# Ten looked-up tables instead of eight in a recommendation tower, and group products in two parts

**Profile.** One profiled execution on the slowest core, in us unless ns is written; L12 is line 12 of the kernel. 1 busy time (PEld: TensorE's weight loads), 2 busy tenths in 40 slices (PEclk: granted clock), 3 DMA queues, 4 the chain that ended last, 5 costly groups with the idle time before them and its releaser, 6 DMA issues.

```text
span 406.9 us, 14068 instructions
## 1 busy us (share of the span) xinstructions
PE 327.1 (80%) x6073; PEld 306.7 (75%) x6073; DVE 236.1 (58%) x718; ACT 141.6 (35%) x302; POOL 285.7 (70%) x295
## 2 busy tenths in 40 slices
PE   0767559874899898989899679996799898988787
PEld 0757449763798798879889578885798797888787
DVE  5898578752188545955396516863178635911323
ACT  2255512430322533163324314161332624162422
POOL 5777787777777777777777777777777777777000
PEclk9998969987899988998999989998889989998989
DMA  6997617332354235332454135332354234441000
GB/s 175 256 222 206 202 36 174 90 116 53 106 138 135 55 93 135 93 114 55 119 137 126 48 91 132 91 122 53 92 143 118 82 88 100 124 122 48 21 3 1
DMA packets 39675, 43.90 MB, mean 108 GB/s; under 512 B 26709, under 2 KB 31086, under 8 KB 39615
## 3 DMA queue, kind: packets, MB, share of 16 engines
q1 hardware_dynamic: 30399, 24.12, 22.1%
q0 software_dynamic: 9216, 18.89, 18.1%
HBM read 38.13 MB, written 4.85 MB: 106 GB/s over the span
## 4 chain that ended last, share of the span: by engine, by line
PE 34%; POOL 31%; DVE 17%; issue 14%; DMA 3%; ACT 0%; POOLq 0%
POOL emb L361 31%; DVE onehot L805 15%; PE misc_ps L474 12%; PE hot_ps L391 6%; PE turn_ps L410 5%; PE dots_ps L430 4%; PE hot_ps L430 3%; DMA emb<-tbl,index 2%; PE misc_ps L527 1%; DVE h_lo L784 1%; PE hot_ps L474 1%; PE turn_ps L474 1%; PE dots_ps L474 1%; DMA index<-ids_tiles 0%; PE misc_ps L452 0%
## 5 line engine op out<-in xcount | busy, mean ns | idle before, releaser
L361 POOL DMA_INDIRECT emb<-tbl,index x288 | 284.9, 989 | 89.3 <-issue 86.3
L805 DVE TENSOR_SCALAR onehot<-ids_cast,row_id 125x256 fp32r<-125x256 int32 x512 | 160.5, 381 | 19.9 <-PE hot_ps L391 17.0
L391 PE MATMUL hot_ps<-onehot,hot_hi 125*128 125x256 f32 x512 | 133.7, 299 | 23.3 <-DVE hot_lo L784 16.8
L391 PE MATMUL hot_ps<-onehot,hot_lo 125*128 125x256 f32 x512 | 129.3, 290 | 0.0
L391 PEld LDWEIGHTS hot_ps<-onehot,hot_hi 125*128 125x128 f32 x512 | 102.3, 200 | 29.2 <-issue 20.3
L391 PEld LDWEIGHTS hot_ps<-onehot,hot_lo 125*128 125x128 f32 x512 | 102.4, 200 | 0.0
L410 PE MATMUL turn_ps<-ident,emb 128*128 128x128 f32 x288 | 47.3, 304 | 23.1 <-DMA emb<-tbl,index 14.7
L649 ACT ACTIVATE embT_all<-hot_ps 128x256 f32<-128x256 f32 x64 | 28.2, 524 | 94.5 <-PE hot_ps L391 90.7
L410 PEld LDWEIGHTS turn_ps<-ident,emb 128*128 128x128 f32 x288 | 36.6, 157 | 27.3 <-DMA emb<-tbl,index 16.0
L649 ACT ACTIVATE embT_all<-turn_ps 128x512 f32<-128x512 f32 (+1 forms) x64 | 39.4, 653 | 37.9 <-PE turn_ps L410 37.7
L430 PE MATMUL dots_ps<-embT_all 128*32 128x26 f32 x2048 | 31.9, 200 | 23.2 <-issue 22.4
(11 more groups left out here) (112 smaller groups left out, 350.9 us busy)
## 6 DMA issues: line engine op xcount, KB each, us to landing
ids_cast<-ids_hot SPq DMA_DIRECT2D x9, 640.0 KB
spill<-dots SPq DMA_DIRECT2D x28, 169.0 KB
emb<-tbl,index POOLq DMA_INDIRECT x288, 2.6
ids_cast<-ids_hot SPq DMA_DIRECT2D x8, 384.0 KB
dots<-tbl SPq DMA_DIRECT2D x3, 448.0 KB
pairs_all<-tbl SPq DMA_DIRECT2D x3, 448.0 KB
dense<-dense_t SPq DMA_DIRECT2D x9, 128.0 KB, 2.8
h<-tbl SPq DMA_DIRECT2D x2, 448.0 KB
```

The costliest lines, as they stand in the source:

```text
L361: pool.indirect_dma_start(emb[:, t, n * D:(n + 1) * D], None, tables[table], bass.IndirectOffsetOnAxis(index[:, t, table:table + 1], 0)).t ...
L391: mm = nc.tensor.matmul(out, part[:, c * D:(c + 1) * D], onehot[0:HOT_K, unit, c, :], start=(c == 0 and part is high), stop=(c == HOT_CH - ...
L805: out = nc.vector.tensor_scalar(onehot[0:HOT_K, n % UNITS, c, :], ids, row_id[0:HOT_K, c:c + 1], None, ALU.is_equal)
```

**Timings so far.**

- measured time, median of 3 runs (lowest to highest): 411.31 us (405.24 to 412.25)
- the profiled execution: its time / its span: 408.88 us / 406.9 us
- mean granted clock of TensorE, of full speed: 0.929
- busy: TensorE matmuls: 327.1 us, 80%
- busy: VectorE / ScalarE: 236.1 us, 58% / 141.6 us, 35%
- busy: GpSimd: 285.7 us, 70%
- chain that ended last: TensorE / GpSimd / VectorE / issue: 34% / 31% / 17% / 14%
- one-hot chunks (line 805): 512: 160.5 us busy
- transposes of gathered rows (line 410): 288: 47.3 us busy

**Computes.**

```python
e = stack([tbl_0[ids[:, 0]], ..., tbl_25[ids[:, 25]]], axis=1)   # 2048 x 26 x 128
sd = einsum('bfd,bd->bf', e, dense)
ss = einsum('bfd,bgd->bfg', e, e)
z = concatenate([dense, sd, ss[:, iu, ju]], axis=1)              # iu, ju: 325 pairs f < g
h = concatenate([z, dense], axis=1)                              # 2048 x 607
h = maximum(h @ W_top1 + b_top1, 0)                              # 512
h = maximum(h @ W_top2 + b_top2, 0)                              # 256
y = h @ W_top3
```

**Modification.** Tables 23 and 24 (1,250 rows, as 10 chunks of 125) are kept in SBUF as well, and from half 1 on they are looked up and not gathered. The one-hot buffer, three tables of 8 chunks, becomes a ring of 22 chunks. `gram` takes a function that is called between its second and third bank: for tile 0 the last three quarters of the second part of layer 2, for tile 1 the last quarter of layer 1. The rows in `embT` stand 27 apart and not 32. VectorE's `h1_lo_out` moves behind the half's one-hot chunks. At the end, parts of layer 1 and layer 3 change places, and other banks are used. The scratch of dynamic DMAs is set to 4,096 bytes.

```diff
+BIG_CH = 10
+BIG = [23, 24]
+GATHERED = [t for t in range(TABLES) if t not in HOT + BIG]
+ORDER = GATHERED + BIG + HOT
+CHUNKS = [HOT_CH] * NH + [BIG_CH] * NB
+LOOKED = (8, 10, 10, 10, 10, 10, 10, 10)
+RING = 22
...
+def row_groups(k):
+    count = TABLES - LOOKED[k]
+    first = [list(range(a, a + 4)) for a in range(0, 12, 4)]
+    return first + ([list(range(12, 16)), list(range(16, 18))] if count == NG else [[12, 13], [14, 15]])
...
+        embT = sb("embT", [D, 2, JT * SPG * SLOTS + 6])
+        onehot = sb("onehot", [128, RING, HALF], f32r)
...
+            def look_up(out, high, low, at, count):
+                for c in range(count):
+                    for side, part in enumerate((high, low)):
+                        mm = nc.tensor.matmul(out, part[:, c * D:(c + 1) * D], onehot[0:HOT_K, (at + c) % RING, :],
+                                              start=(c == 0 and side == 0), stop=(c == count - 1 and side == 1))
...
-            def gram(k, t):
+            def gram(k, t, between=None):
...
                 for b in range(GB):
+                    if b == GB // 2 and between:
+                        between()
...
-                gram(k, 0)
+                gram(k, 0, None if p < 0 else lambda: layer2(p, 1, 1, M1))
...
+                gram(k, 1, None if last else lambda: layer1(q, M1 - 1))
...
+            def one_hots(first, last):
+                for chunk in range(first, last):
+                    k = max(i for i in range(NHALF) if chunks_before(i) <= chunk)
+                    i = table_of(chunk) - tables_before(k)
+                    c = chunk - chunks_before(k, i)
+                    old = chunk - RING
+                    if old == 0 or (old > 0 and table_of(old) != table_of(old - 1)):
+                        dve.wait_ge(hot_done, table_of(old) + 1)
...
+            def one_hots_rest(k):
+                one_hots(chunks_before(k) + RING, chunks_before(k + 1))
...
             def half(k):
                 q, p, last = k - 1, k - 2, k == NHALF - 1
+                one_hots_rest(k)
+                if k == 1:
+                    split(W2)
                 if p >= 0:
-                    h1_lo_out(p, 0)
-                    h1_lo_out(p, 1)
-                one_hot_again(k, UNITS)
-                if p >= 0:
-                    h1_lo_out(p, 2)
-                    h1_lo_out(p, 3)
-                for n in range(UNITS + 1, NH):
-                    one_hot_again(k, n)
+                    for i in range(M1):
+                        h1_lo_out(p, i)
                 dense_rows(k)
...
-    nc = _bacc.Bacc("TRN2", target_bir_lowering=False, num_devices=1)
+    nc = _bacc.Bacc("TRN2", target_bir_lowering=False, num_devices=1, dynamic_dma_scratch_size=4096)
```

More of the change, by code:

```diff
@@ L50, with group_of, group_rows_through, tables_before @@
 HOT = [6, 8, 10, 11, 17, 19, 21, 25]
[L51 to L55, removed]
+BIG_CH = 10
+BIG = [23, 24]
+GATHERED = [t for t in range(TABLES) if t not in HOT + BIG]
+ORDER = GATHERED + BIG + HOT
+NB, NH = len(BIG), len(HOT)
+NG = len(GATHERED) + NB
+LOOK = HOT + BIG
+CHUNKS = [HOT_CH] * NH + [BIG_CH] * NB
+LOOKED = (8, 10, 10, 10, 10, 10, 10, 10)
+RING = 22
+EARLY = 3
+def row_groups(k):
+    count = TABLES - LOOKED[k]
+    first = [list(range(a, a + 4)) for a in range(0, 12, 4)]
+    return first + ([list(range(12, 16)), list(range(16, 18))] if count == NG else [[12, 13], [14, 15]])
+def group_of(k, n):
+    return next(g for g, rows in enumerate(row_groups(k)) if n in rows)
+def group_rows_through(k, g):
+    return sum(len(row_groups(i)[g]) for i in range(k + 1))
+def tables_before(k):
+    return sum(LOOKED[:k])
+def copies_before(k):
+    return tables_before(k) // 2
+def chunks_before(k, i=0):
+    return sum(sum(CHUNKS[:n]) for n in LOOKED[:k]) + sum(CHUNKS[:i])
+def table_of(chunk):
+    k = max(i for i in range(NHALF) if chunks_before(i) <= chunk)
+    return tables_before(k) + max(i for i in range(LOOKED[k]) if chunks_before(k, i) <= chunk)
+GR = (NG + 3) // 4
 GPB = 8
 GB = JT // GPB
-UNITS = 3
-HB = (NH + 1) // 2
 TURNS = "a" * GR + "avavavav"[:GR]
@@ L197, in build @@
         end_full, end_v, end_a, end_hi, end_lo = (sem(f"end_{x}") for x in ("full", "v", "a", "hi", "lo"))
-        END_BACK = misc_ps + turn_ps
-        END_PAIR, END_LAYER1 = misc_ps, [ps[:, 0:HALF] for ps in hot_ps + dots_ps]
+        END_BACK = turn_ps + dots_ps
+        END_PAIR, END_LAYER1 = turn_ps, [ps[:, 0:HALF] for ps in (*hot_ps, misc_ps[1], dots_ps[0])]
         END_LAYER2, END_LAYER3 = [ps[:, 0:HALF] for ps in turn_ps], misc_ps[0]
         END_H1, END_H2, END_Y = 2, 5, 6
-        DOTS_PS = hot_ps + dots_ps
+        DOTS_PS = [hot_ps + dots_ps] * (2 * NHALF - 1) + [dots_ps + turn_ps]
         block = ctx.enter_context(nc.Block())
         def rows(slot, first, count):
-            return embT[:, slot, :, :, first:first + count]
+            v = embT[:, slot, 0:JT * SPG * SLOTS].rearrange("d (j s r) -> d j s r", j=JT, s=SPG)
+            return v[:, :, :, first:first + count]
         def dots_part(t, b, side):
@@ L214, in dots_part, with dots_bank @@
             return dots[64 * side:64 * side + 64, :, at:at + GPB]
-        def dots_bank(b, side):
-            v = DOTS_PS[b % 4][64 * side:64 * side + 64, 0:GPB * 32].rearrange("p (g c) -> p c g", g=GPB)
+        def dots_bank(tile, b, side):
+            v = DOTS_PS[tile][b % 4][64 * side:64 * side + 64, 0:GPB * 32].rearrange("p (g c) -> p c g", g=GPB)
             return v[:, 0:COLS, :]
         jobs = [(n % RAW, HOT_K, HOT_CH * D, hot_hi[:, n, :], hot_lo[:, n, :]) for n in range(NH)]
-        jobs.append((2, 128, M1 * H2, w2_hi[:, :], w2_lo[:, :]))
+        jobs.append((0, HOT_K, BIG_CH * D, big_hi[:, 0, :], big_lo[:, 0, :]))
+        part = BIG_CH // 2 * D
+        jobs.append((2, HOT_K, part, big_hi[:, 1, 0:part], big_lo[:, 1, 0:part]))
         jobs.append((1, 128, 2 * H1, w1p_hi[:, 0:2 * H1], w1p_lo[:, 0:2 * H1]))
+        jobs.append((2, HOT_K, part, big_hi[:, 1, part:], big_lo[:, 1, part:]))
         jobs.append((2, FK[2], H1, w1p_hi[0:FK[2], 2 * H1:3 * H1], w1p_lo[0:FK[2], 2 * H1:3 * H1]))
         jobs.append((1, 128, H1, w1d_hi[:, :], w1d_lo[:, :]))
-        TJ, NJ, FOLD = NH, len(jobs), len(jobs) - 1
+        jobs.append((2, 128, M1 * H2, w2_hi[:, :], w2_lo[:, :]))
+        BIG_A, BIG_B0, W1P, BIG_B1, W1P_LAST, FOLD, W2 = range(NH, NH + 7)
+        TJ, NJ = NH, len(jobs)
+        TABLE_JOBS = [*range(NH), BIG_A, BIG_B0, BIG_B1]
+        NEEDS = [*range(NH), BIG_A, BIG_B1]
         def landed(slot, through):
-            return sum(32 if j < TJ else 16 for j in range(through + 1) if jobs[j][0] == slot)
+            return sum(32 if j in TABLE_JOBS else 16 for j in range(through + 1) if jobs[j][0] == slot)
         def staged(eng, j):
@@ L242, in load_cast @@
             def load_cast(part, half, first=0):
-                a, b = (first * HALF, UNITS * HALF) if part == 0 else (UNITS * HALF, NH * HALF)
+                a, b = (first * HALF, EARLY * HALF) if part == 0 else (EARLY * HALF, (NH + NB) * HALF)
                 src = ids_hot[bass.ds(half, 1), a:b]
@@ L253, in _ @@
             sources = [tables[t].rearrange("(p c) d -> p (c d)", c=HOT_CH) for t in HOT]
-            sources.append(w2.rearrange("(a p) n -> p a n", p=128))
+            big = [tables[t].rearrange("(p c) d -> p (c d)", c=BIG_CH) for t in BIG]
+            sources += [big[0], big[1][:, 0:part]]
             sources.append(w1_pairs[0:256, :].rearrange("(a p) n -> p a n", a=2))
+            sources.append(big[1][:, part:])
             sources.append(w1_pairs[256:, :])
             sources.append(w1_dense.rearrange("(a p) n -> p a n", a=2))
+            sources.append(w2.rearrange("(a p) n -> p a n", p=128))
             def load_job(j):
@@ L290, in _ @@
             load_job(7)
-            sp.wait_ge(onehot_ready, UNITS)
+            load_job(BIG_A)
+            load_job(BIG_B0)
+            sp.wait_ge(onehot_ready, EARLY)
             load_cast(0, 1)
@@ L295, in _ @@
             sp.dma_start(b2s[:, :], b2).then_inc(s_consts, 16)
-            for j in range(TJ, NJ):
+            for j in range(W1P, NJ):
                 load_job(j)
@@ L354, in gather @@
             def gather(k, t):
-                if k is not None:
+                if k:
                     pool.wait_ge(index_ready[t], k)
@@ L359, in gather @@
                 pool.nop(nofuse=True)
-                for n, table in enumerate(GATHERED):
+                for n, table in enumerate(ORDER[:TABLES - LOOKED[k]]):
                     pool.indirect_dma_start(
                         emb[:, t, n * D:(n + 1) * D], None, tables[table],
-                        bass.IndirectOffsetOnAxis(index[:, t, table:table + 1], 0)).then_inc(gathered[t][n // 4], 16)
+                        bass.IndirectOffsetOnAxis(index[:, t, table:table + 1], 0)).then_inc(gathered[t][group_of(k, n)], 16)
             for t in range(2):
-                gather(None, t)
+                gather(0, t)
             for k in range(1, NHALF):
```

(197 more changed lines are left out.)

44 lines of the change are left out of this document (18 added, 26 removed).

**After the run.** Slower: a run takes 4.3% more time than it did.

| | before | after |
|---|---|---|
| median | 411.38 us (10 runs) | 426.74 us (10 runs) |
| lowest to highest | 405.24 to 414.08 us | 423.21 to 432.56 us |
| ratio, 95% interval | | 1.0434 (1.0372 to 1.0495) |
| profiled execution: span | 406.9 us | 425.8 us |
| mean granted clock of TensorE | 0.929 | 0.972 |

The ratio is taken from the fast runs alone, those within 1.5% of the fastest of their kernel; the two medians, over all runs, stand at 1.037.

A forecast was written before the change was run, and what follows sets the result against it. GpSimd's gathers and TensorE fed by VectorE's one-hot tiles were both taken as nearly the bound. Look-up's +45 us and the start's 2, less savings of 14.7, 17, 4.6, 5 and 2, gave about +3 us: 414 us, range 400 to 424.

The forecast's parts named there:

- GpSimd would stop binding: GpSimd's gathers in seven halves: 28 fewer take 36 us off, leaving about 42 us a half, no longer the bound.
- the waits and the lower clock after them: TensorE: gather waits vanish, -14.7 us; matmuls slowed by a lower granted clock after those waits, about -5 us.
- VectorE would pace the look-up, +6.4 us a half: Look-up stage: VectorE makes 62 one-hot chunks after the first table, not 40; +45 us in seven halves.
- its way to the other side: Look-up: more one-hot overlap, TensorE's pace, 4 us a half, about 397 us; chance 0.2 for faster by over 2%.
- The failed step: Group products on TensorE: products put between fill unexplained stops of 1.4 us each, some 1.2 us in 14 places, -17 us.
- Transposes, the end and the start: 28 transposes at 0.16 us, -4.6 us; end reordered, -2 us; new tables' loads and splits at the start, some 2 us.

**Why it came out slower than predicted.**

The main cause of the slower time is the look-up of two more tables on an engine that was already setting the pace there: VectorE makes one-hot tiles at 0.31 us each (62 in 19.20 us), TensorE uses one in 0.24 us, and the look-up grew from 18.0 to 24.5 us in each of halves 2 to 6, by 6.8 us in half 7 and by 11.1 in half 1, some 51 us in all. Everything else together gave back some 32 us, and the profiled span went from 406.9 to 425.8 us. With the two tables gathered again and the rest of the change kept, the kernel took 406.6 us in place of 426.7.

- **GpSimd would stop binding.** Right. After the change it waited 47.1 us for indices, and TensorE's waits for gathered rows fell from 14.7 to 2.8 us. In halves 2 to 6 they stood, 8.5 us in all, in the stage of layer 3, the transposes of tile 1 and layer 1. With the group products in one piece, so that layer 1 is whole in this stage as before the change, it went from 12.6 to 9.4 us a half, 16 us in five halves. In half 1, where the other 6.2 us of them stood, all that follows the look-up went from 33.6 to 23.3 us. The forecast gave 19.7 us to the waits and the lower clock after them (of which 5 us was an estimate with no row to it), somewhat less than came back.
- **VectorE would pace the look-up, +6.4 us a half.** Right in mechanism, and in size for halves 2 to 7: the traces show +6.5 us as a mean of halves 2 to 6. Half 1 was 4.7 us dearer than forecast; VectorE waited there 3.2 us for the ids. That it is VectorE and not TensorE's 40 more products was shown by writing only half of each tile's columns from half 1 on (the other columns keep what stood there, so that half of the looked-up rows are wrong): 399.9 us, the look-up at 20.7 us, VectorE waiting for TensorE. The forecast had named this as its way to the other side, 397 us and 4 us a half if the stage went at TensorE's pace; the stage then grew by 2.7 us. At that pace the ten tables were a gain (399.9 us against 411.4).
- **The failed step: "the products put between should fill" the stops in the group products, "some 1.2 us in 14 places, -17".** With the products put back in one piece the kernel took 429.6 us, only 2.8 us more than with them parted. The step assumed that whatever is put between takes the place of a stop and leaves nothing behind where it was. In tile 0 the nine products of layer 2 had covered ScalarE's copy of the last transposed rows; moved away, they left TensorE idle there for 0.57 us a half (this wait rose by 3.6 us in all). In tile 1 some stops of up to 2.4 us came in the first part, ahead of the products. So the stops shrank by 6.7 us in all, from 22.4 to 15.7, and the new wait took back more than half of it. With the products parted but the two tables gathered, the stops were still 21.4 us. The stops come at fixed places in TensorE's instruction stream and not in the tile, as the last section shows, so that, once the stream is changed, what is put in the middle of a tile meets one only by chance. These 14 us that did not come are as much as the whole miss of 12.7 us (414 forecast, 426.7 measured). The other misses about cancel: the look-up took some 5 us more than forecast, nearly all in half 1, and the waits for gathers, the start and the end gave back about as much more.
- **Transposes, the end and the start.** 28 fewer transposes saved about 0.12 us each where they run in a row (8 in 0.93 us), 3.3 us, not 4.6: the forecast had taken the busy time of pipelined matmuls. What follows the start of the last half grew by only 2.4 us (66.5 to 68.9) in spite of 6.8 us more look-up. The start did not delay the rest: half 2 begins at 111.2 us, where it was 111.5, since what half 1 lost in its look-up it gained in the waits behind it. The terms of the sum add up to 3.7 us and not to 3, which changes nothing.

The Trainium skill says in "VectorE: DVE Perf Modes", section "The TRN2 errata — SBUF-src ops pay a fixed extra latency per instruction", that an operation from SBUF pays a fixed cost per instruction and not a factor. The traces agree: a tile of 256 columns took 0.31 us in a row (62 in 19.20 us) and one of 128 columns 0.21 to 0.22 us (8 in 1.67 us, 16 in 3.58 us), so that half the columns is far from half the time.

**What to carry to other kernels.**

Before work is moved off the engine that is issuing without a break, look at how long the others really stand still for it: here 36 us of gathers went away, and TensorE had stood still for 14.7 us of them. Price the moved work on the slowest engine of the stage that it enters, here 20 tiles at VectorE's 0.31 us and not at TensorE's 0.24. And when instructions are moved into a gap, ask what they were covering in their old place, and whether the gap will still be there when the stream of instructions has changed.

**What the runs showed that was not expected.**

TensorE stops within the group products for 0.5 to 2.2 us while the profile shows no wait, once in each 256 such products in the kernel before. These stops are not at a fixed place in a tile: with the instruction stream changed, they came in the first part, the second part or in layer 3. They are at a fixed place in the stream. Numbered through all records of TensorE (matmuls, weight loads and its sequencer's), the 18 stops of 0.45 us or more for which the trace of the kernel before shows no wait (16 in group products, two in layer 1) come at place 194 to 196 of a block of 256, every one, and so do 13 of 14 in the changed kernel. The exception, 0.6 us in half 0, comes behind a wait for gathers.

Beside the data queues the profile page, part 3, lists an instruction queue (q8), here before and then after:

```profile
q8 instruction: 48, 0.79, 0.8%
...
q8 instruction: 50, 0.82, 0.8%
```

These are packets of 16,384 bytes, one for each 253 matmuls and weight loads of TensorE (12,146 for 48, 12,650 for 50). Each of the 18 stops before the change ends 1.27 to 1.63 us after such a packet has landed, and each of the 13 in the changed kernel 1.19 to 1.60 us. In no trace of this case do two packets begin less than 3.29 us apart, while 128 group products with their weight loads, one block's worth, run in about 1.8 us (237.99 to 239.77 in the timeline of the changed kernel). So the stops are read here as waits for the next block of instructions. Time and place speak for it in both traces; no run took the fetches away. The products put between are instructions of the same stream: they shift where in a tile a block ends. With them parted the stops fell from 22.4 to 15.7 us with ten tables looked up, but were 21.4 us with eight.

The Trainium skill, in "Runtime: NRT & Kernel Launch", section "Instruction fetch mechanics", says that instructions are streamed in blocks of 16 KiB, 256 instructions, by a DMA queue and that this is mostly hidden. The trace agrees with the block and its size; it was not hidden here, as 22.4 us of the 406.9 us before the change went to such stops.

The changed kernel's granted clock was the higher one, 0.972 against 0.929 of full speed; the slower kernel was not the one with the lower clock. From half 1 on, TensorE's granted clock fell from 2.4 to 1.2 GHz 12 times before the change and 4 times after it. Before, three of the falls came in or right behind a wait for gathers and nine in or within 3 us behind one of the stops; after, all four came behind a stop.
